# The third node stage of a graph network without GpSimd: batch norm on VectorE, the bias in the product, normed rows in the held rows' place

**Trace summary.** The page is one execution under the profiler, slowest core; times in us unless marked ns, Lnnn a source line. Parts: engine busy times, 40 slices in busy tenths (PEclk is TensorE's granted clock), DMA queues, the critical chain, the costliest instruction groups (busy, mean ns, idle before and its releaser), DMA issues. The chain is left out here.

```text
span 6834.4 us, 70049 instructions
## 1 busy us (share of the span) xinstructions
PE 3182.2 (47%) x15168; PEld 2606.2 (38%) x15168; DVE 3635.0 (53%) x9838; ACT 2096.3 (31%) x4702; POOL 4513.3 (66%) x3287
## 2 busy tenths in 40 slices
PE   3643334755644446546632444046656665724300
PEld 3531112345622223345522334035655665624300
DVE  4420006635500046439956766896555877666654
ACT  3532222211111112125534555064223554501000
POOL 5747774777877737766668882355846841378687
PEclk7555556767755557665555555555556787856555
DMA  7941110167722211478879995154545876867732
GB/s 156 214 121 36 35 35 18 33 173 192 230 51 51 51 27 34 97 174 219 219 175 222 244 242 148 23 143 121 139 112 155 246 226 199 257 144 193 177 78 67
DMA packets 803366, 936.74 MB, mean 137 GB/s; under 512 B 506807, under 2 KB 592256, under 8 KB 801527
## 3 DMA queue, kind: packets, MB, share of 16 engines
q1 hardware_dynamic: 609616, 754.95, 42.3%
q0 software_dynamic: 193536, 179.63, 12.2%
HBM read 510.97 MB, written 423.04 MB: 137 GB/s over the span
## 5 line engine op out<-in xcount | busy, mean ns | idle before, releaser
L1184 POOL DMA_INDIRECT t_agg<-edges_sums,out_idx x400 | 476.1, 1190 | 292.7 <-DVE edges_sums L1484 171.4
L1376 DVE TENSOR_TENSOR edges_zr<-edges_xs,edges_xd 125x768 f32<-125x768 f32 x50 | 47.9, 958 | 1148.6 <-DMA edges_xd<-t_h,dst_idx 551.9
L1643 POOL DMA_INDIRECT totals<-t_c,now_idx x400 | 516.0, 1290 | 191.7 <-issue 121.3
L1566 PE MATMUL edges_pY<-edges_w,edges_zc 96*125 96x384 f32 x800 | 404.9, 676 | 214.8 <-DVE edges_msg L1505 176.7
L1395 PE MATMUL edges_pT<-ident,edges_zr 125*96 125x125 f32 x400 | 94.2, 416 | 621.9 <-DVE edges_es L1380 621.9
L1566 PEld LDWEIGHTS edges_pY<-edges_w,edges_zc 96*125 96x125 f32 x800 | 202.6, 262 | 414.9 <-DVE edges_msg L1505 215.7
L2263 POOL DMA_INDIRECT out_dram<-out_x,fin_idx x201 | 272.5, 1356 | 98.1 <-issue 97.5
L1505 DVE SCALAR_TENSOR_TENSOR edges_msg<-edges_pY,edges_al,edges_msg 125x96 f32<-125x96 f32 x1200 | 296.2, 309 | 76.2 <-ACT edges_msg L1550 75.2
L2083 POOL DMA_INDIRECT edges_x<-t_v,now_idx x200 | 294.0, 1470 | 58.1 <-issue 57.8
L1395 PEld LDWEIGHTS edges_pT<-ident,edges_zr 125*96 125x96 f32 x400 | 73.1, 194 | 666.4 <-issue 563.8
L407 POOL DMA_INDIRECT place<-t_pos,src_idx x200 | 264.8, 1324 | 93.1 <-issue 86.5
(11 more groups left out here) (515 smaller groups left out, 11217.8 us busy)
## 6 DMA issues: line engine op xcount, KB each, us to landing
t_g<-third_out SPq DMA_DIRECT2D x50, 700.0 KB
agg_c<-t_agg SPq DMA_DIRECT2D x100, 339.5 KB
held<-d_y SPq DMA_DIRECT2D x100, 336.0 KB
fourth_in<-t_g SPq DMA_DIRECT2D x100, 336.0 KB
t_agg<-first_blank POOLq DMA_DIRECT2D x8, 2462.9 KB, 19.1
t_h<-first_h SPq DMA_DIRECT2D x50, 364.0 KB
t_x<-second_h SPq DMA_DIRECT2D x50, 364.0 KB
e_rx<-own_xd SPq DMA_DIRECT2D x26, 672.0 KB
```

The source lines that it names most:

```text
L1184: pool.indirect_dma_start(out=t_agg, out_offset=GATHER(ap=out_idx[:, s * K + k:s * K + k + 1], axis=0), in_=sums[:, k, :], in_offset=None) ...
L1566: last = pe.matmul(pY[:, k, 0:H * D], zc[:, t.b, g, (k % HALF) * P:(k % HALF + 1) * P], w[:, :], start=True, stop=True)
L1643: pool.indirect_dma_start(out=rows_[:, t, :], out_offset=None, in_=table, in_offset=GATHER(ap=now_idx[:, t:t + 1], axis=0)).then_inc(s_g[r ...
```

**Starting point.**

- time, median of 3 runs: 6827.59 us (6823.45 to 6837.48)
- the profiled execution, its own time: 6836.47 us
- span of its profile: 6834.4 us
- mean granted TensorE clock: 0.601
- busy: PE / VectorE / ScalarE / GpSimd: 3182.2 / 3635.0 / 2096.3 / 4513.3 us
- first and last VectorE pass of the stage `third` into `third_out`: 3055.3 and 3504.8 us

**Reference program.**

```python
out = (out - mu) / jnp.sqrt(var + EPS_BN) * gamma[l] + beta[l]     # batch norm, over all nodes
x = jax.nn.relu(out) + x_res                                       # end of the first graph network
...
x = x + _L0_gnn_ref(h, ...)
h = jnp.maximum(_layernorm(x, axis=-1), 0.0)
x = x + _L1_gnn_ref(h, ...)
...
# in _L1_gnn_ref(x, ...), where x is the h above:
h = (x @ W).reshape(n, HEADS, C_HEAD)
a_src = jnp.einsum('nhc,hc->nh', h, att_src)
a_dst = jnp.einsum('nhc,hc->nh', h, att_dst)
...
out = out + bias
out = out + x
```

**Patch.** The two GpSimd passes of the batch norm become two VectorE passes at the head of the same step. The bias goes into the 97th row of the weights, so the GpSimd pass that added it is gone, and VectorE adds the product to the normed rows instead of to normed rows plus bias. The normed rows are written over the step's place in `held`, so the ring `h` is gone; the ring of the first output goes from two to four. The wait for the second output's buffer moves from GpSimd's bias add to VectorE's read of the product. TensorE's instructions for the stage are written out over all steps instead of looped. Counts of semaphores that follow from this are left out below.

```diff
--- before.py
+++ after.py
@@ -598,10 +598,10 @@
             tight = kind == "layer" and lone
             deeps = [2 if tight and j else deep for j in range(len(loads))]
             ins = [sb(f"in{j}", [P, deeps[j], K, wid(w)]) for j, (_, w) in enumerate(loads)]
-            R_h = 2 if tight else {"first": 8, "join": 2}.get(kind, 4)
-            h = sb("h", [P, R_h, K, row_w])
+            R_h = 2 if tight else {"first": 8}.get(kind, 4)
+            h = sb("h", [P, R_h, K, row_w]) if kind != "join" else None
             h_out = {"first": 0, "gat": 0, "last": 3 if edge else None}.get(kind)
-            rings = [R_h if j == h_out else deep if j == 0 and fronts else 2 if held is not None or tight else 4
+            rings = [R_h if j == h_out else 4 if kind == "join" and j == 0 else deep if j == 0 and fronts else 2 if held is not None or tight else 4
                      for j in range(len(stores))]
             outs = [h if j == h_out else sb(f"out{j}", [P, rings[j], K, wid(w)]) for j, (_, w) in enumerate(stores)]
             part_of = lambda j: None if kind != "join" else stores[j][1]
@@ -637,7 +637,7 @@
             s_norm, s_h, s_tr, s_hT = signal("normed"), signal("h_ready"), signal("turned"), signal("hT_ready")
             s_mm, s_ev, s_ev2 = signal("product_ready"), signal("product_used"), signal("product_used2")
             s_dve, s_dve0, s_pc = signal("dve_chain"), signal("dve_chain0"), signal("pool_chain")
-            s_hb, s_gram, s_affine = signal("h_bias"), signal("summed"), signal("affine_ready")
+            s_gram, s_affine = signal("summed"), signal("affine_ready")
             s_dves, s_dves0 = signal("scale_chain"), signal("scale_chain0")
             used = {"first": s_h, "gat": s_h, "join": s_front, "layer": s_front, "gcn": s_front if lone else s_pool,
                     "last": s_front}[kind]
@@ -695,7 +695,7 @@
                 return outs[j][:, t.c % rings[j]]
 
             def buf_h(t):
-                return h[:, t.c % R_h]
+                return held[:, bass.ds(t.s * K, K), :] if kind == "join" else h[:, t.c % R_h]
 
             def arrived(eng, t, which):
                 for j in which:
@@ -776,10 +776,11 @@
                         dve.scalar_tensor_tensor(buf_h(t)[:, :, 0:D], held[:, bass.ds(t.s * K, K), :], 0.0,
                                                  buf_in(0, t), ALU.max, ALU.add).then_inc(s_h.sem, 1)
                     if kind == "join":
-                        c = Chain(dve, s_dve, 4, t.s)
+                        c = Chain(dve, s_dve, 6, t.s)
+                        o = held[:, bass.ds(t.s * K, K), :]
+                        c.link(dve.tensor_tensor(o, o, over(bn_s), ALU.mult))
+                        c.link(dve.tensor_tensor(o, o, over(bn_t), ALU.add))
                         arrived(dve, t, (0, 1))
-                        dve.wait_ge(s_pool.sem, s_pool.at(t.s + 1))
-                        o = held[:, bass.ds(t.s * K, K), :]
                         c.link(dve.scalar_tensor_tensor(o, o, 0.0, buf_in(0, t), ALU.max, ALU.add))
                         stream_free(t)
                         dve.tensor_tensor(buf_out(0, t), o, buf_in(1, t), ALU.add).then_inc(s_front.sem, 1)
@@ -851,9 +852,9 @@
                         stored(dve, t, 1)
                         dve.tensor_copy(buf_out(1, t), ps[:, :, 2 * H:ROW]).then_inc(s_ev.sem, 1)
                     if kind == "join":
-                        dve.wait_ge(s_hb.sem, s_hb.at(t.s + 1))
-                        r = buf_out(1, t)[:, :, ROW:ROW + D]
-                        dve.tensor_tensor(r, ps[:, :, 0:D], r, ALU.add).then_inc(s_ev.sem, 1)
+                        stored(dve, t, 1)
+                        dve.tensor_tensor(buf_out(1, t)[:, :, ROW:ROW + D], ps[:, :, 0:D], buf_h(t), ALU.add)\
+                            .then_inc(s_ev.sem, 1)
                     if kind in ("layer", "gcn"):
                         stored(dve, t, fronts)
                         if lone:
@@ -905,8 +906,6 @@
                 def norm_last(t):
                     if h_out is not None:
                         stored(act, t, h_out)
-                    if kind == "join" and t.after(2):
-                        act.wait_ge(s_hb.sem, s_hb.at(t.s - 1))
                     x = buf_in(0, t) if kind == "first" else buf_out(0, t)
                     apply(t, min(L, 1), x, buf_h(t), ACT.Relu, s_scale, s_h)
 
@@ -990,8 +989,11 @@
                 if kind == "last" and lone:
                     gram_edge(pe, gram, zeros, True)
                 both = [(N1, turn), (N1 + to_product, product)]
-                pipeline(pe, NS, (both[::-1] if product_first else both)
-                         + ([(B + 1, sums_of)] if kind == "last" else []), U)
+                both = both[::-1] if product_first else both
+                if kind == "join":
+                    written_out(NS, both)
+                else:
+                    pipeline(pe, NS, both + ([(B + 1, sums_of)] if kind == "last" else []), U)
                 if kind == "last" and edge:
                     gram_edge(pe, gram, zeros, False)
 
@@ -1013,7 +1015,7 @@
                     pool.wait_ge(s_clear.sem, s_clear.at(16 * 8))
                     for b in range(2):
                         pool.wait_ge(s_placed[b].sem, s_placed[b].at(16 * K * len(range(b, ESTEP, 2))))
-            elif lone:
+            elif lone or kind == "join":
                 @block.gpsimd
                 def _(pool):
                     woven.pool(pool)
@@ -1027,12 +1029,6 @@
                         pool.nop(nofuse=True)
                         pool.tensor_tensor(o, o, over(bn_t), ALU.add).then_inc(s_pool.sem, 1)
 
-                    def add_bias(t):
-                        pool.wait_ge(s_h.sem, s_h.at(t.s + 1))
-                        stored(pool, t, 1)
-                        pool.tensor_tensor(buf_out(1, t)[:, :, ROW:ROW + D], buf_h(t), over(bia), ALU.add)\
-                            .then_inc(s_hb.sem, 1)
-
                     def affine(t):
                         c = Chain(pool, s_pc, 1, t.s)
                         pool.wait_ge(s_norm.sem, s_norm.at(t.s + 1))
@@ -1054,8 +1050,8 @@
                             pool.tensor_tensor(mid[:, t.c % R_mid], mid[:, t.c % R_mid], dinv_of(t), ALU.mult)\
                                 .then_inc(s_pool.sem, 1)
 
-                    pipeline(pool, NS, {"gat": [(0, batch_norm)], "join": [(0, batch_norm), (3, add_bias)],
-                                            "layer": [(0, add_aggregate), (4, affine)]}
+                    pipeline(pool, NS, {"gat": [(0, batch_norm)],
+                                        "layer": [(0, add_aggregate), (4, affine)]}
                              .get(kind, [(0, add_aggregate)]), U)
 
         for sg in s_in + s_out:
...
@@ -2297,7 +2293,7 @@
                            gat=(A["L0_gnn_W"][1], A["L0_gnn_att_src"][1], A["L0_gnn_att_dst"][1], H, 0, 2 * H))
             else:
                 node_phase("third", "join", [(t_x1, D), (A["x"], D)], [(t_g, (ROW + D, WIDE)), (t_g, (0, ROW + D))], ROW,
-                           [(0, A["L1_gnn_W"], None)], held=held, bias=A["L1_gnn_bias"],
+                           [(0, A["L1_gnn_W"], A["L1_gnn_bias"])], held=held,
                            gat=(A["L1_gnn_W"], A["L1_gnn_att_src"], A["L1_gnn_att_dst"], H, D, None))
         if layer == 0:
             gat_edges("edges1", t_x1, A["L0_gnn_W"][1], with_term=True)
```

More of the change, by code:

```diff
@@ L1066, in node_phase @@
             once += [s_var, s_dev, s_scale, s_dves]
-            s_dve.base += {"first": 3, "join": 4, "layer": 3, "last": 4}[kind] * NS
+            s_dve.base += {"first": 3, "join": 6, "layer": 3, "last": 4}[kind] * NS
         if kind == "join":
-            once += [s_ev2, s_hb]
+            once += [s_ev2]
         if kind == "last":
@@ L1075, in node_phase @@
             once += [s_front]
-        if kind != "first" and not lone:
+        if kind not in ("first", "join") and not lone:
             once += [s_pool]
-        if kind in ("gat", "join", "layer") or edge:
+        if kind in ("gat", "layer") or edge:
             once += [s_pc]
```

**Effect.** The edit saved 0.79% of the run time.

The changed kernel took 6778.65 us (median of 5 runs, 6763.2 to 6792.93) against 6827.59 us for the kernel before, run beside it: 0.9921 of the time, 95% interval 0.9899 to 0.9944. That is 49 us by the medians and 54 us by the ratio (38 to 69 us by its interval), where 32 us had been forecast.

What follows compares the result with a forecast made beforehand. VectorE's 8.0 us of work, with DMA tight, was taken to set the third stage's step at 8.2 us instead of 8.77; 28 us from fifty steps plus about 4 us from the drain gave 32 us: 6796 us, between 6772 and 6824.

Steps and rivals of the forecast that it cites:

- VectorE's work, forecast as 8.0 us a step: Third node stage: five VectorE passes 5.2 us, statistics 1.4 and seven small operations 1.4 make 8.0 us a step.
- The sign from which the prediction took the blocking: Third node stage: a 125x8 VectorE operation lasts 1.78 us beside a GpSimd pass, the two before it 0.15 each.
- The 0.2 us a step added for DMA: Third node stage: 1.95 MB in 8.0 us needs 244 GB/s, share 0.95; called tight, so step put at 8.2 us.
- the forecast step gain of 28 us: Third node stage: fifty steps at 0.57 us less each, from 8.77 to 8.2 us, give 28 us.
- The wait for the store, said to go: GpSimd's 140.4 us wait for stores before its bias add goes, as the output buffer is wanted only when the product is read.
- The drain, forecast as 4 us: End of the third node stage, where the bias add waits for one more store: about 4 us gained.
- TensorE written out, forecast to change little: Third node stage: writing out TensorE's instructions should change little, since a step doesn't wait for TensorE.
- The way to a slower kernel: VectorE without slack, waits for ScalarE and loads 1.2 us a step: 9.3 us a step, about 6852 us; slower had chance 0.07.

**Why the prediction was right in direction and short in size.**

**The main cause.** VectorE set the step of this stage before and sets it now. Before, it was busy 8.22 us of an 8.77 us step, and 3.1 us of that was time in which it was held off by the three GpSimd passes: with GpSimd gone it is busy 7.01 us, of which 2 x 0.96 us are the new batch norm passes, so its old work is 5.1 us. Of the 3.1 us, 2.8 stand in four operations that nobody changed: the second residual add fell from a mean of 1541 ns to 958, and three small operations of the layer norm on 125x8 values from 971, 938 and 829 ns to at most 167. Giving up 3.1 us of blocking for 1.9 us of work brings the step to 7.68 us and the stage down by 59.3 us in the two traces, 53.1 of them in its steps; the kernel ran at 0.9921 of its time. That GpSimd beside VectorE is enough to do this is shown: one GpSimd pass a step that nobody waits for, added to the changed kernel, took it from 7.68 to 9.16 us a step and to 6850 us, with a 0.96 us multiplication drawn out to 2.53 us. The Trainium skill ("SBUF — State Buffer", "Who interferes with whom") has this as a rule for VectorE operations with two SBUF inputs, and the trace agrees: those three small operations have two SBUF inputs and took 0.83 to 0.97 us each before and 0.17 us after, while the one-input statistics took 0.245 us each with and without GpSimd.

**VectorE's work, forecast as 8.0 us a step.** The mechanism was right, that the blocking goes and that VectorE's own work then sets the step; the size was 0.3 us too large. In the step that the trace after shows in full, the five passes take 5.10 us from start to start (forecast 5.2), the statistics 1.41 (1.4) and the seven small operations 1.28 (1.4, estimated at 0.2 each): 7.79 us. The mean of the 49 intervals is 7.68. The sign from which the prediction took the blocking, an operation of 1.78 us beside a GpSimd pass, was read rightly, though the two operations before it took 0.26 and 0.16 us in the trace and not 0.15 each.

**The 0.2 us a step added for DMA.** Mis-sized: nothing was to be added. A share of 0.95 was read as close to a limit. The changed kernel's steady part ran at 0.97 and 252 GB/s with 3.3 us of load waits on VectorE in the whole stage, and with one VectorE pass left out (the addition of the batch norm's second factor) DMA went to 1.09 and 274 GB/s. These two sizes, 8.2 us against 7.68, are the gap between the forecast step gain of 28 us and the 53 us in the traces.

**The wait for the store, said to go.** GpSimd's 140.4 us of waiting for stores went with its bias add; two waits of VectorE, 5.1 us, are left, both in the drain, from the last residual add to the next block's first load. The prediction gave this no price in the steps, and none is shown. In the stage of the kernel before, VectorE waited for that GpSimd pass three times (waits: engine, line, waited for, us in total, times, longest):

```profile
DVE third_out L856 <- POOL third_out L1033: 11.8, 3, 5.6
```

All three lie in the drain; in the 49 intervals of the steps VectorE waited for GpSimd not once. With the bias pass and its wait put back into the changed kernel, GpSimd waited 268.8 us for stores and the kernel took 6782.9 us, against 6778.7. Idle time of GpSimd was thus no cost to the steps in itself. Whether the landing of the stores cost something in the kernel before by setting when the pass started, and so what it collided with, was not run.

**The drain, forecast as 4 us.** Measured 4.2 us (27.5 to 23.3): VectorE's 11.8 us of waits for the bias pass gave way to 5.1 us for stores and 4.7 us for the last product. **TensorE written out, forecast to change little.** Right: alone in the kernel before it gave 0.9988 with 1 inside its interval.

**The way to a slower kernel**, VectorE's waits for ScalarE and for loads coming to 1.2 us a step (8.0 and 1.2 make 9.2 us, not the 9.3 it names), did not happen: VectorE's time outside its instructions went from 0.54 to 0.67 us a step.

**How the parts divide.** They don't add up. With the batch norm back on GpSimd the changed kernel still ran at 0.9948 of the time before, so folding the bias, with the rest of the change, gives about two thirds of the gain (0.0052 of 0.0079). With the bias back on GpSimd it ran at 0.9923, so moving the batch norm, with the rest of the change, gives nearly all of it. Each pass costs only what it happens to collide with. The rest is TensorE written out, worth nothing measurable, and the new buffers (normed rows in `held`, four buffers for the first output), which no run tried alone. In the 49 intervals of the kernel before, VectorE waited 1.1 us in all for ScalarE and never for GpSimd or a store, so the old buffers held it up in no step directly; they may have set what GpSimd's passes collided with. Why the bias pass costs more beside two other GpSimd passes (8.77 against 8.11 us a step, with the difference in buffers) than alone (7.74 against 7.68) was not run separately.

**What to carry to other kernels.**

Look for operations whose mean is several times their shortest: a 125x8 operation of 0.97 us that takes 0.17 us elsewhere was blocked here, and the trace counted it as busy time of the engine that was blocked. Work put on GpSimd to relieve a full VectorE can cost VectorE more than the work itself; here it was cheap beside VectorE's one-input statistics, beside its addition of a product from PSUM, or behind a VectorE pass that had already started. So its place in the step matters as well as its length. And before a transfer share near 1 is charged as a limit, look whether anything in the trace waits for the transfers.

**What the runs showed of the hardware that had not been expected.**

A GpSimd pass of 1.8 us cost VectorE 1.48 us a step when it started just ahead of a two-input pass and 0.38 us when it started beside the statistics. An operation that takes the product from PSUM and one input from SBUF is not held off either; with the batch norm on GpSimd, one lies wholly inside a GpSimd pass at its usual 0.96 us, and the next two-input operation of 125x8 then waits for the end of that pass (3255.80 + 1.82 = 3257.62; 3257.05 + 0.60 = 3257.65):

```profile
3255.80 1.82 POOL L1029 TENSOR_TENSOR held<-held,bn_s 125x768 f32 x1 [6.25 <-ACT held L897]
...
3255.94 0.96 DVE L855 TENSOR_TENSOR third_out<-third_pO,held 125x768 f32<-125x768 f32 x1
...
3257.05 0.60 DVE L456 SCALAR_TENSOR_TENSOR third_tmp<-third_tmp 125x8 f32<-125x8 f32 x1
```

The blocking goes both ways: where VectorE had started first, GpSimd's bias pass took 2.59 us instead of 1.80. And a DMA share of 1 in the profile is no ceiling: it read 1.09, at 274 GB/s.
